# Decoder layer on eight cores: attention scores from 32-row matmuls on projected halves, in place of rows moved by DMA

## The diff under test

The halves of q and k stay on the partitions where the projection leaves them. The 128 partitions hold four groups of 32 rows (`r_rows`), and each score product is three matmuls of 32 contraction rows, alternating between two row groups that write two banks. In `scores` the two halves of the output partitions alternate as well. The shift by the maximum is a matmul of its own: a constant with a single -1 per 32 rows (`key_rows`, `shift_rows`) selects the row of transposed maxima; for S the same matmul adds the ALiBi rows. Of matmuls other than masks, `max_scores` has 640 (192 before) and `scores` 576 (128 before). The spreads read 128 partitions by 1024 in place of 96 by 2048. The scratch area and all DMAs through it are gone, and so is the scaling of Wq on ScalarE. Raw weights have buffers of their own. The order of the work on every engine changes, the rope's table goes over GpSimd's queue, self-attention's probabilities no longer stand behind the rope of the cross keys in ScalarE's order, and 14 matmuls of zeros come first on TensorE.

```diff
-ROWS = E // NG
+ROWS = 32
+NR = P // ROWS
+NG = NR * EC
+IDX = 8
+NWARM = 14
...
-        move_rows(S, 0, 0)
-        move_rows(S, 0, 1)
-        load_rows(S, 0, 0)
-        load_rows(S, 0, 1)
-        store_angles()
...
-        shift_row(S, 0)
...
         def spread_q(L, t):
-            dve.wait_ge(L.qr[t], 32)
+            dve.wait_ge(L.lo[0], EC * (t + 1) if L is S else t + 1)
...
             for h in L.spreads(1):
-                nc.vector.tensor_scalar(q3(L, t)[0:L.SPLIT, :, :, bass.ts(h, SEQ)].rearrange("r g b q -> r (g b) q"),
-                                        Qr[t][:].rearrange("r g (b q) -> r (g b) q", q=SEQ),
+                nc.vector.tensor_scalar(qh(L, t)[:, :, :, :, bass.ts(h, SEQ)].rearrange("p a c b q -> p (a c b) q"),
+                                        part16[0][t][:].rearrange("p a c (b q) -> p (a c b) q", q=SEQ),
                                         head_rows[L][:, h:h + 1], None, ALU.mult).then_inc(L.spread[1], 1)
...
+        def max_scores(L, t, pair):
...
+            r0, col = 2 * pair % NR, IDX * (2 * pair // NR)
+            for i in range(IDX):
+                c, b, h = (col + i) // (BPT * L.G // 2), (col + i) // (L.G // 2) % BPT, i % (L.G // 2)
+                for q_part, k_part in ((0, 0), (0, 1), (1, 0)):
+                    for r, bank in zip((r0, r0 + 1), banks):
+                        rows = r_rows[r]
+                        last = nc.tensor.matmul(bank[:, bass.ts(i, SEQ)], q[rows, q_part, c, b, bass.ts(h, P)],
+                                                k[rows, k_part, c, i_chunk[b]],
+                                                start=L is C and i == q_part == k_part == 0, stop=True,
+                                                skip_group_check=True)
...
+                if L is S:
+                    for r, bank in zip((r0, r0 + 1), banks):
+                        last = nc.tensor.matmul(bank[:, bass.ts(i, SEQ)], query_rows[r_rows[r]],
+                                                key_rows[r_rows[r], c * BPT + b], start=False, stop=True,
+                                                skip_group_check=True)
...
+        def scores(L, t, pair):
...
+            cols = L.G * SEQ
+            for n, (pr, c) in enumerate(itertools.product(range(NP) if L is S else (2 * pair // NR,), range(EC))):
+                for k_part, q_part in ((0, 0), (0, 1), (1, 0)):
+                    for b, (r, bank) in itertools.product(range(2), zip((r0, r0 + 1), psX)):
+                        b4, rows = 2 * pr + b, r_rows[r]
+                        nc.tensor.matmul(bank[b * SEQ:(b + 1) * SEQ, bass.ts(n, cols)],
+                                         keys[rows, k_part, c, i_chunk[b4]], q[rows, q_part, c, b4],
+                                         start=L is C and n == q_part == k_part == 0, stop=True, skip_group_check=True)
+                for h in range(L.G // 2):
+                    for b, (r, bank) in itertools.product(range(2), zip((r0, r0 + 1), psX)):
+                        b4, rows = 2 * pr + b, r_rows[r]
+                        row = (c * BPT + b4) * (L.G // 2) + h
+                        at = n * cols + h * P
+                        last = nc.tensor.matmul(bank[b * SEQ:(b + 1) * SEQ, at:at + P],
+                                                (key_rows if L is S else shift_rows)[rows, row], shift[rows],
+                                                start=False, stop=True, skip_group_check=True)
...
-        act.wait_ge(s_w["wq"], 16)
-        nc.scalar.activation(s_raw["wq"], s_raw["wq"], ACT.Copy, scale=S.d ** -0.5).then_inc(s_wq_scaled, 1)
```

More of the change, by code:

```diff
@@ L7 @@
+import itertools
 from contextlib import ExitStack
@@ L109, with __init__ @@
 class Attention(Norm):
-    def __init__(self, sem, heads, const_rows, rope):
+    def __init__(self, sem, heads, rope):
         super().__init__(sem)
@@ L115, in __init__ @@
         self.G = heads // NG
[L116 to L121, removed]
+        self.BLOCKS = EC * BPT * self.G // 2
+        self.STEPS = NR * self.BLOCKS // IDX
+        self.PAIRS = self.STEPS // 2
         self.VS = 2 * (self.d + 1)
@@ L196, in build @@
     cs = sb("cos_sin", [P, 2, NT * TOK], F32)
-    mx = [sb(f"maxima{t}", [P, C.MCOL], F32) for t in range(NT)]
-    mT = [sb(f"maxima_t{t}", [C.MCOL, P], F16) for t in range(NT)]
+    mx = sb("maxima", [P, NT, P], F32)
+    mT = sb("maxima_t", [P, NT, P], F16)
+    self_rows = sb("self_rows", [P, IDX * SEQ + P], F16)
+    key_rows = self_rows[:, 0:IDX * SEQ].rearrange("p (i n) -> p i n", i=IDX)
+    query_rows = self_rows[:, IDX * SEQ:]
+    shift_rows = sb("shift_rows", [P, 2 * IDX, SEQ], F16)
+    zeros = sb("zeros", [P, 512], BF16)
+    first = sb("first_tables", [P, 2], F32)
     rec = sb("sums_inv", [P, NP, C.heads // 2, 2], F32)
@@ L213, in build @@
     pack = sb("small_inputs", [P, sum(PACK.values())], F32)
[L214 to L217, removed]
+    rope_pack = sb("rope_inputs", [P, sum(ROPE.values())], F32)
+    part = {}
+    for buf, widths in ((pack, PACK), (rope_pack, ROPE)):
+        at = 0
+        for n, width in widths.items():
+            part[n] = buf[:, at:at + width]
+            at += width
     bqk = part["bqk"].rearrange("p (o c) -> p o c", o=2)
     ident, rope_cols, pos = part["ident"], part["rope_cols"], part["pos"]
-    head_rows = {S: part["s_heads"][0:S.SPLIT], C: part["x_heads"][0:C.SPLIT]}
+    head_rows = {S: part["s_heads"], C: part["x_heads"]}
     store = sb("self_w_then_hidden", [P, 4, 2, EC * E], F32R)
[L224 to L227, removed]
+    gates = sb("x_then_gates", [P, 2, 2, 512], F32)
+    th = [gates[:, 0, b] for b in range(2)]
+    hid = [gates[:, 1, b] for b in range(2)]
+    x_raw = [gates[:, 0, t].rearrange("p (c n) -> p c n", c=EC) for t in range(NT)]
+    ctx_all = gates[:, 1, 0]
+    ctx_raw = [ctx_all[:, bass.ts(t, TOK)].rearrange("p (c n) -> p c n", c=1) for t in range(NT)]
     h_parts = [[store[:, j, part].rearrange("p (h n) -> p h n", h=HPJ) for part in range(2)] for j in range(JOBS)]
@@ L312, in build @@
     i_chunk = [slice(SEQ * b, SEQ * (b + 1)) for b in range(BPT)]
-    scratch = {L: a[f"{n}_scratch"] for L, n in ((S, "s"), (C, "x"))}
+    r_rows = [slice(ROWS * r, ROWS * (r + 1)) for r in range(NR)]
     x_out = out.rearrange("(t r p) e -> t p r e", r=NP, p=P)
@@ L341, in _ @@
     def _(sp):
[L342 to L368, removed]
         def store(t):
@@ L497, in hidden_low, with self_masks, shift_columns, angle_table @@
                                     h_parts[j][0].bitcast(F32), ALU.subtract).then_inc(f_hlo, 1)
-        pool.dma_start(biases[:], a["biases"]).then_inc(s_const, 16)
+        def self_masks():
+            pool.wait_ge(s_pack, 16)
+            for mask, raw in ((mask_q, "mask_q"), (mask_k, "mask_k")):
+                nc.gpsimd.tensor_copy(mask[:].rearrange("p (h n) -> p h n", n=SEQ),
+                                      part[raw].rearrange("p (h n) -> p h n", h=1).to_broadcast([P, 512 // SEQ, SEQ]))\
+                    .then_inc(s_mask, 1)
+            nc.gpsimd.tensor_copy(ident_bf[:], ident).then_inc(s_mask, 1)
+        def shift_columns():
+            nc.gpsimd.tensor_copy(shift_rows[:], part["sel"].rearrange("p (i n) -> p i n", n=1)
+                                  .to_broadcast([P, 2 * IDX, SEQ])).then_inc(s_sel, 1)
+        def angle_table():
+            pool.wait_ge(s_sines, 2)
+            waits_alone(pool)
+            for k in range(2):
+                pool.dma_start(table[:, k].rearrange("r (b n) -> b r n", n=ANGLES),
+                               angle[:, 2 + k]).then_inc(s_table, 16)
+            pool.wait_ge(s_table, 32)
+            waits_alone(pool)
+            pool.dma_start(cs[:].rearrange("p k n -> p (k n)"), table.rearrange("(o c) k n -> o c (k n)", o=1)
+                           .to_broadcast([P // 8, 8, 2 * NT * TOK])).then_inc(s_cs, 16)
         nc.gpsimd.memset(minus_half[:], -0.5).then_inc(s_set, 1)
@@ L892, in angles @@
             nc.vector.tensor_scalar(cos, cos, -1.0, HALF_PI, ALU.mult, ALU.add).then_inc(step, 1)
[L894 removed]
+        nc.vector.memset(zeros[:], 0.0).then_inc(s_zeros, 1)
+        angles()
+        dve.wait_ge(s_pack, 16)
         low(0, 0)
+        spread_q(S, 0)
         low(0, 1)
[L897 to L903 removed]
+        maxima(S, 0, 0)
+        maxima(S, 0, 1)
         low(1, 0)
+        maxima(S, 0, 2)
+        maxima(S, 0, 3)
+        shifts(S, 0)
         dve.wait_ge(s_const, 16)
         place_v(0)
[L907 removed]
+        spread_q(S, 1)
         low(1, 1)
[L909 to L916 removed]
         maxima(S, 1, 0)
         maxima(S, 1, 1)
[L919 removed]
+        place_v(1)
         maxima(S, 1, 2)
[L921 removed]
         maxima(S, 1, 3)
@@ L924, in _ @@
         normalise(S, 0, 0)
-        by_sin(1)
+        normalise(S, 0, 1)
         attn_low(S, 0, 0)
-        rotated(1)
-        normalise(S, 0, 1)
-        rot_low(1)
+        swapped(0)
         residual(S, 0, 0)
+        by_sin(0)
         attn_low(S, 0, 1)
-        normed(S, 0, 0)
```

(211 more changed lines are left out.)

433 lines of the change are left out of this document (162 added, 271 removed).

## What the kernel has to compute

```python
# x (64, 64, 256), ctx (64, 64, 128), pos (64, 64, 2); all float32
x = layernorm(x + self_attention(x))        # 16 heads of 16, causal, ALiBi bias
x = layernorm(x + cross_attention(x, ctx))  # 32 heads of 8, axial rope on q and k by pos
x = layernorm(x + ffn(x))                   # (silu(x Wg') * (x Wu')) Wd', hidden 1024
# self:  softmax(q k' / 4 + causal - slope_h |i - j|) v Wo' + bo
# cross: softmax(rope(q) rope(k)' / sqrt(8)) v Wout + bout
```

## Baseline

| | before |
|---|---|
| time, median of 2 runs | 172.53 us (170.91 to 174.14) |
| profiled execution, its own time | 172.63 us |
| its span, slowest core (core 2; the eight: 166.3 to 171.1) | 171.1 us |
| PE busy | 114.1 us (67%), 1188 matmuls |
| DVE, ACT, POOL busy | 91.1, 54.5, 51.9 us |
| DMA | 13.61 MB, of it 2.65 MB written |
| PE busy in L1100 (`max_scores`), masks aside | 12.8 us, 192 matmuls |
| PE busy in L1128 (`scores`), masks aside | 12.0 us, 128 matmuls |

### One profiled run, no edit

How to read it: one execution, slowest core, us unless ns; L and a number is a source line. 1 busy time by engine, 2 the same in 40 slices (tenths; PEclk the granted TensorE clock), 3 DMA queues, 4 the chain that set the end, 5 groups by cost and what they waited for, 6 DMA issues and landing times.

```text
span 171.1 us, 3572 instructions; the slowest of 8 cores (166.3 to 171.1 us)
## 1 busy us (share of the span) xinstructions
PE 114.1 (67%) x1188; PEld 97.7 (57%) x1188; DVE 91.1 (53%) x191; ACT 54.5 (32%) x90; POOL 51.9 (30%) x61
## 2 busy tenths in 40 slices
PE   0099946009887783616163069589899999999960
PEld 0078834005565572515062057479689999999950
DVE  0004899338457657576498074615355653456453
ACT  0404340005324546411651072234451434032400
POOL 5600620049600195440209600001010435126302
PEclk9999997555589999555855555975999999999995
DMA  5894463984103948201302300000000000000101
GB/s 102 196 291 89 122 173 95 229 186 173 59 6 142 328 178 256 87 14 49 92 0 65 96 0 4 0 8 0 0 6 6 0 0 4 0 0 31 34 0 63
DMA packets 8834, 13.61 MB, mean 80 GB/s; under 512 B 1300, under 2 KB 7060, under 8 KB 8804
## 3 DMA queue, kind: packets, MB, share of 16 engines
q1 hardware_dynamic: 8592, 12.82, 25.9%
q0 software_dynamic: 224, 0.56, 1.7%
HBM read 10.67 MB, written 2.65 MB: 78 GB/s over the span
## 4 chain that ended last, share of the span: by engine, by line
PE 43%; DMA 26%; issue 10%; DVE 10%; ACT 4%; POOL 2%; SPq 2%; DVEq 1%; POOLq 0%; ACTq 0%
PE pv L1146 6%; DMA cos_sin<-cos_sin_table 5%; DMA q<-in_f_wg 4%; DMA x_split_parts<-q 4%; DMA q_rows<-x_split_parts 4%; PE chain L1031 4%; PE max_scores L1100 3%; PE chain L1033 3%; PE chain L1032 3%; DMA probs<-in_s_wq 3%; DMA s_split_parts<-k 3%; DVE q L769 3%; PE max_scores L1031 2%; PE max_scores L1033 2%; PE scores L1033 2%
## 5 line engine op out<-in xcount | busy, mean ns | idle before, releaser
L490 POOL TENSOR_TENSOR rstd<-rstd,minus_half 128x1 f32<-128x1 f32 x12 | 6.7, 560 | 59.5 <-DVE rstd L832 57.6
L1146 PE MATMUL pv<-values,probs 128*64 128x64 f32 x384 | 19.2, 255 | 2.0 <-ACT probs L602 2.0
L602 ACT ACTIVATE probs<-scores 128x512 f32<-128x512 f32 x24 | 14.0, 595 | 18.5 <-PE scores L1128 18.3
L1146 PEld LDWEIGHTS pv<-values,probs 128*64 128x64 f32 x384 | 17.0, 166 | 4.1 <-issue 3.4
L777 DVE TENSOR_REDUCE maxima<-max_scores 128x8 f32<-128x512 f32 x18 | 11.8, 685 | 6.8 <-PE max_scores L1100 6.7
L496 POOL TENSOR_TENSOR self_w_then_hidden<-s_k,self_w_then_hidden 128x512 fp32r<-128x512 f32 x7 | 9.0, 1290 | 13.2 <-ACT self_w_then_hidden L641 13.2
L473 POOL TENSOR_TENSOR rot<-rot,cos_sin 128x512 f32<-128x512 f32 x4 | 5.6, 1393 | 20.6 <-DMA cos_sin<-cos_sin_table 12.8
L1039 PE MATMUL chain<-q,probs 128*128 128x256 f32 x16 | 5.6, 515 | 8.7 <-ACT probs L645 8.7
L1128 PE MATMUL scores<-q,x_k 97*64 97x256 f16 x64 | 7.9, 340 | 4.7 <-DMA q<-maxima_t 4.7
L769 DVE TENSOR_SCALAR q<-q_rows,small_inputs 96x2048 f16<-96x2048 f16 x10 | 7.4, 786 | 5.3 <-DMA q_rows<-x_split_parts 4.7
L1100 PE MATMUL max_scores<-x_k,q 96*128 96x64 f16 x96 | 5.8, 226 | 6.4 <-DVE q L769 6.3
(11 more groups left out here) (168 smaller groups left out, 353.7 us busy)
## 6 DMA issues: line engine op xcount, KB each, us to landing
probs<-in_late_w SPq DMA_DIRECT2D x2, 512.0 KB, 9.0
q<-in_f_wg SPq DMA_DIRECT2D x1, 1024.0 KB, 7.6
q<-in_f_wu SPq DMA_DIRECT2D x1, 1024.0 KB, 10.3
probs<-in_f_wd SPq DMA_DIRECT2D x2, 512.0 KB, 5.3
q<-in_x_T SPq DMA_DIRECT2D x2, 256.0 KB, 5.6
s_split_parts<-q SPq DMA_DIRECT2D x4, 128.0 KB
s_split_parts<-k SPq DMA_DIRECT2D x4, 128.0 KB
q_rows<-s_split_parts SPq DMA_DIRECT2D x2, 256.0 KB, 4.4
```

The lines of the kernel that those rows point to most:

```text
L602: nc.scalar.activation(PT[pr][:, bass.ts(x, 512)], psX[k % 2][:], ACT.Exp).then_inc(L.exp, 1)
L1146: last = nc.tensor.matmul(psO[pr][(h % 2) * SEQ:(h % 2 + 1) * SEQ, col:col + VW], PT[pr][:, bass.ts(h, SEQ)], vb(L, t)[:, pr, h * L.VS:h * ...
```

## Timing with the edit

The edit cost 12.7% of the run time.

| | before | after |
|---|---|---|
| time, median | 172.19 us (170.66 to 175.28, 10 runs) | 193.62 us (192.44 to 196.35, 11 runs) |
| ratio to before, 95% interval | | 1.127 (1.121 to 1.134) |
| profiled execution, span of its slowest core | 172.63 us, 171.1 us | 198.22 us, 196.7 us |
| PE busy, matmuls in the trace | 114.1 us, 1188 | 148.7 us, 2098 |
| DMA | 13.61 MB | 8.56 MB |

The change makes the kernel slower by 12.7%. The profiled execution after it was one of the slower ones, its cores spread from 183.4 to 196.7 us, so what follows says how far its cores agree.

The account below looks back on a forecast made before the run. Up to the feed-forward part the kernel was taken as bound by latency, not by a busy engine. 172.5 - 36 (waits removed) + 10 (score matmuls) + 4 (displaced work) = 150.5; predicted 150 us, range 139 to 163.

Parts of the forecast that it names:

- 36 us of removed waits: Chain before the feed-forward part: gains of 16 (early start), 7 (shift row), 11 (cross-attention) and about 2 (scaling of Wq).
- 10 for more score matmuls: Both attentions: 1216 score matmuls for 320 would take about 35 us, 10 more than before.
- 4 for work that had stood in the gaps: VectorE's and ScalarE's work once done in the gaps now stands closer to the path: 4 us given back.
- The early start: Self-attention: about 10 us from the halves of q and k (17.0 us) to the first product with values, gain 16.
- a shift row of tile 1: After self-attention's chain to 43.3 us: this row's wait held PE for 7.4 us; removing it gains 7.
- the removed DMA waits would shorten the later stages: Cross-attention, first rotated q to maxima of tile 1: two round trips go, 24.1 us shrinks to about 13, gain 11.
- row groups overlap: Score matmuls on TensorE: row groups overlap, two at a time in the maxima, up to four in the scores; about 35 us.
- The strongest case against the forecast: Small matmuls run one by one without row-group overlap: +52 us in place of +10, about 190 us; slower given 0.07.
- The price of the score products: Both attentions: all 1216 score matmuls together take about 35 us, against 24.8 before.

## Looking back

### Why the prediction was wrong

The prediction was 150 us, as 172.5 less 36 us of removed waits, plus 10 for more score matmuls, plus 4 for work that had stood in the gaps. Measured: 193.62 us.

The main cause of the slowdown is TensorE work that the change adds, and the low clock at which it runs. Before, one matmul over 96 contraction rows made all three products of the float16 halves; after, each is a matmul of its own on 32 rows, and 960 such matmuls stand for 320, beside masks and shifts. With the two products that have a low half left out of both attentions, the kernel took 173.25 us for 193.62, which is 20.4 of the 21.4 us lost; left out of cross-attention alone, 180.63 us, so 13.0 us of it lie there and 7.4 in self-attention.

The step of the prediction that failed most is another: that the removed DMA waits would give 36 us. Counted from start to start and without waits, the score matmuls take 19.3 to 21.1 us before (by core), 33.9 to 37.7 after, and 16.0 to 17.7 with the low products left out. So that last kernel has about 3 us less of them than the kernel before, and none of the DMA waits. By the prediction's gains it should take about 137 us (172.5 - 36 + 4 - 3). It takes 173.25, so the gains were not there.

- **The early start held, for the most part.** The prediction had self-attention's first product with values at about 27 us instead of 43.3, and 2 us earlier still without the scaling of Wq, since neither scratch rows nor the rope's table stand before it. It came at 26.6 to 28.6 us by core.
- **One wait was counted twice.** The prediction added 7 us to its gains for a shift row of tile 1 that held TensorE for 7.4 us. The timeline of the kernel before has that wait at the scores of tile 0, up to 38.63 us, so it lies inside the stretch of 17.0 to 43.3 us that had been counted already. The shift row of tile 1 held TensorE for 0.63 us:

```profile
38.63 0.58 PE L1123 MATMUL scores<-mask_k,ident_bf 128*128 128x512 bf16 x1 [7.41 <-DMA q<-maxima_t]
...
52.10 0.38 PE L1123 MATMUL scores<-mask_k,ident_bf 128*128 128x512 bf16 x1 [0.63 <-DMA q<-maxima_t]
```

- **That the removed DMA waits would shorten the later stages failed.** The prediction let the 24.1 us from the first rotated q to the maxima of tile 1 shrink to 13. No DMA wait is left, but the stretch still takes 25.2 us (84.1 to 109.3), and 21.6 us when GpSimd made the low halves of weights later. VectorE, ScalarE and TensorE had done other work there under the DMAs, which now is the path: the spread, tile 1's transposes, projection and rope, maxima, and a spread again. Part of it is order: before, TensorE made tile 1's transposes (76.3 us) ahead of tile 0's first maxima (87.0); after, they stand behind these maxima and begin at 88.3 us, though VectorE had finished their input at 82.7. What the other order would give was not tested. The way from the first q projection to the first rotated q also grew, from 9.1 us to 14.9. Self-attention's stage grew from 24.3 us to 40.6 on the slowest core and to 31.9 on the shortest. Even with the low products left out it takes 32.6, in part because the cross keys' projection (2.6 us of TensorE) moved into it, and because TensorE pauses there for 3.4 us with nothing in the trace that it waited for. The prediction gave 4 us back for all this; in the kernel without the low products an earlier start of 18 us (24.9 for 43.3) was given back entirely.
- **That row groups overlap was right.** 48 maxima matmuls took 1.39 us, 29 ns each at half clock, and 12 score matmuls of 256 columns 0.64 us, 53 ns each. The strongest case against the forecast said that they would not overlap and that this would give 190 us. It named nearly the measured time by luck, for a reason that the trace contradicts. The Trainium skill, TensorEngine Tiling (Array Packing), Key Properties, says that different tiles can load weights and multiply in parallel; by that, the trace agrees, with those 29 ns.
- **The price of the score products was right, their increase was not.** The prediction put them at 35 us, and they took 33.9 to 37.7. But it set this against 24.8 us before, a busy time that holds the overlapping ends of matmuls; from start to start these took about 20. So the increase is 14 to 17 us and not 10. In cross-attention eight pairs of row groups cost 8 x (1.39 + 1.85) = 25.9 us, for about 13.4 before.
- **The clock was missing from the sum.** From cross-attention's first product with values to the feed-forward part the granted clock was 0.80 before and 0.52 after, although TensorE was busy for 92% of it after (35.77 of 38.70 us) and 88% before. That is the lower of its two levels, 1.2 GHz, nearly throughout. Full-array matmuls of zeros raised it to 0.69, and the same blocks ran in 0.89 us for 1.39; zeros on 32 rows left it at 0.57. The Trainium skill, TensorE: Matmul & The Clock Gate, section "What's actually happening", says that the gate is set by how busy the engine has been recently. By that, 92% busy should have brought the upper level; the measurement decides, and the clock stayed at 0.52. What it costs can be read between cores that ran the same instructions: one core of the kernel after was granted 0.70 and took 34.0 us for the stage where others took 38.7. Without the low products cores at 0.73 took 29.2 us and cores at 0.56 took 31.5; the kernel before took 26.9 at 0.80. So, as an estimate from these cores, of the 11.8 us that the stage lost 4.7 are the clock, 4.8 the low products at the better clock, and 2.3 the rest: the shift matmuls and what is left of the clock's difference, which no run separates. The same holds elsewhere: in self-attention's stage the clock was 0.58 on the slowest core (40.6 us) and 0.86 on the shortest (31.9). Added zeros did not pay for themselves (198.87 us in all).
- **VectorE beside GpSimd was a small part.** The three spreads of tile 1 took 5.55 us while GpSimd made low halves of weights and 1.28 us once it waited, and the kernel fell to 191.04 us, 2.6 less. The Trainium skill, GPSIMD Engine Reference, Specifications, says that GpSimd shares its SBUF interfaces with VectorE, with contention for VectorE's two-port modes. The trace agrees that the two contend in this float16 scaling; it does not show the mode.

### What to carry to other kernels

Taking a DMA round trip off the chain is worth only what the other engines leave idle behind it: ask for each stage what they did under the wait, because that becomes the path. Before adding waits up, look where each stands in time, since one may lie inside a stretch already counted. When packing of rows is traded for more and smaller matmuls, price them at the clock that they will be granted; overlapping quarters of the array can be fast for their size while TensorE stays at its lower level, as here. And compare start-to-start times with start-to-start times, not with busy times. An added matmul counts in full where TensorE already goes from block to block without a pause, so look at the saturated stage first, here cross-attention's last one.

### What the runs showed of the hardware

- Matmuls of 32 rows on alternating row groups, into two banks, issue every 29 ns at half clock (64 columns), and every 15 to 19 ns at the full one: in self-attention of the kernel after, groups of 6 and 2 begin 0.12 to 0.14 us apart, and with full-array zeros 48 of them took 0.89 us. Products of 256 columns over two row groups and two output halves take 53 ns each at half clock.
- TensorE busy for 92% of 38.7 us stayed at a granted clock of 0.52. The same 626 matmuls took 34.0 us on a core that was granted 0.70.
- A 128x1024 float16 scaling on VectorE took 0.48 us alone and up to 2.58 us beside GpSimd's float32 subtraction.
- While or just after the last weights were loading, TensorE paused for 0.8 to 3.9 us, by core, inside self-attention's first block of products with values, with nothing in the trace that it waited for. The trace has 2098 matmuls for 1188, and late loading of its instructions is a guess that no run tested; with the low products left out the pause was still 3.4 us on the slowest core.
